# Eight sums of the projection stage moved to ScalarE and GpSimd, and eight more tiles read already transposed

## What was changed

Three things are edited, all in the first stage.

1. The sums of the eight odd tiles 5, 7, ... 19 (`BY_POOL`) leave VectorE. ScalarE scales the PSUM bank by `ra` into one of two buffers of `ch` (`scale_sums`), and GpSimd adds that to the tile (`add_scaled`). TensorE's next use of the bank waits for ScalarE, SP's store of the tile for GpSimd.
2. The statistics of tiles 21 and 23 go from ScalarE to VectorE (`ON_ACT`).
3. Tiles 12 to 31 instead of 20 to 31 are read from the second layout. The twelve places are kept and eight of them used twice: at steps 15, 16, 21 and 22 SP loads two columns each, after a wait for the split of the tile that had the place. The transposes of tiles 12 to 19 are gone.

```diff
-ON_ACT = (6, 8, 10, 18, 20, 21, 22, 23, 24, 25, 26, 27)
+ON_ACT = (6, 8, 10, 18, 20, 22, 24, 25, 26, 27)
...
+BY_POOL = tuple(range(5, 20, 2))
+BY_DVE = tuple(t for t in range(NT) if t not in BY_POOL)
+ND = len(BY_DVE)
...
-HOSTED = tuple(range(20, NT))
+HOSTED = tuple(range(12, NT))
+PLACES = 12
...
-            q = 1 + u // K
+            q = (2, 3, 1, 2, 3)[u // K]
...
+        def wait_read(engine, t):
+
+            if t in BY_POOL:
+                engine.wait_ge(sums_scaled, BY_POOL.index(t) + 1)
+            else:
+                engine.wait_ge(acc_read, BY_DVE.index(t) + 1)
...
-                wait_apart(sp, acc_read, t + 1)
+                if t in BY_POOL:
+                    wait_apart(sp, pool_added, BY_POOL.index(t) + 1)
+                else:
+                    wait_apart(sp, acc_read, BY_DVE.index(t) + 1)
                 sp.dma_start(x1_dram[t // TI, :, t % TI, :], x1(t)).then_inc(x1_stored[t % SR], 16)
...
-                if 5 <= t < 5 + len(HOSTED) // 2:
-                    for u in (2 * (t - 5), 2 * (t - 5) + 1):
+                if 5 <= t < 5 + PLACES // 2 or t in (15, 16, 21, 22):
+                    n = t - 5 if t < 15 else t - 9 if t < 21 else t - 13
+                    for u in (2 * n, 2 * n + 1):
+                        if u >= PLACES:
+                            wait_apart(sp, x_lo, HOSTED[u - PLACES] + 1)
                         sp.dma_start(columns(HOSTED[u]), x_cols[HOSTED[u], :, :]).then_inc(cols_loaded[u], 16)
...
                 if t == 22:
+                    wait_apart(sp, pool_added, len(BY_POOL))
                     load_high_half(NA, 0)
...
-                    wait_apart(sp, x_lo, HOSTED[K])
+                    wait_apart(sp, x_lo, HOSTED[3 * K])
...
-            wait_apart(sp, x_lo, HOSTED[2 * K])
+            wait_apart(sp, x_lo, HOSTED[4 * K])
...
+            def add_scaled(t):
+                n = BY_POOL.index(t)
+                pool.wait_ge(sums_scaled, n + 1)
+                pool.tensor_tensor(xa(t), xa(t), ch[:, n % 2, :], ALU.add).then_inc(pool_added, 1)
+
             for t in range(NT):
+                if t - 1 in BY_POOL:
+                    add_scaled(t - 1)
...
+            def scale_sums(t):
+
+                n = BY_POOL.index(t)
+                act.wait_ge(h_used, t + 1)
+                act.wait_ge(ra_ready, t + 1)
+                if n >= 2:
+                    act.wait_ge(pool_added, n - 1)
+                u = t % XR
+                act.activation(ch[:, n % 2, :], p_bank[t % 3][:], ACT.Copy, scale=ra[:, u:u + 1]).then_inc(sums_scaled, 1)
...
                 if 2 <= t < NT - 2:
                     tile_high(t + 2)
+                if t - 1 in BY_POOL:
+                    scale_sums(t - 1)
...
                 if t >= 3:
-                    pe.wait_ge(acc_read, t - 2)
+                    wait_read(pe, t - 3)
...
-                if t > 0:
+                if t > 0 and t - 1 in BY_DVE:
                     tile_add(t - 1)
```

More of the change, by code:

```diff
@@ L319, in xattn_ffn @@
         acc_read = sem("acc_read")
+        sums_scaled = sem("sums_scaled")
+        pool_added = sem("pool_added")
         w_hi_done = sem("w_hi_done")
@@ L488, in group @@
                 for i in range(TI):
-                    wait_apart(sp, acc_read, NT + TI * g + i + 1)
+                    wait_apart(sp, acc_read, ND + TI * g + i + 1)
                     sp.dma_start(out_v[g, :, i, :], x_cur[:, i, :]).then_inc(out_stored, 16)
@@ L990, in _ @@
                 project(t)
-            pe.wait_ge(acc_read, NT - 2)
+            pe.wait_ge(acc_read, ND - 2)
             pe.wait_ge(block_ready, NA)
@@ L1012, in ffn2 @@
                 if m == 0:
-                    pe.wait_ge(acc_read, NT + TI * g)
+                    pe.wait_ge(acc_read, ND + TI * g)
                 if m < 12:
```

## The program it belongs to

```
n  = layernorm(x);  h = rmsnorm(n) * g_res
h  = h @ W_in.T + b_in                          # 4096x512 by 512x512
p  = rmsnorm(ctx) * g_init                      # 3202 rows, first 512 columns used
s  = scan over the rows of p:  s[i] = a * s[i-1] + u[i]
x1 = x + (s[plug] + h)                          # plug: a row number for each row of x, from the mask
y  = gelu(layernorm(x1) @ w1 + b1) @ w2 + b2    # 512 -> 2048 -> 512
out = x1 + y
```

## The kernel as it stood

| | |
|---|---|
| median of 3 runs | 832.13 us (831.93 to 834.19) |
| profiled execution, own time | 834.93 us |
| its span, first to last instruction | 833.2 us |
| TensorE busy in the span | 822.3 us, 99% |
| VectorE, ScalarE, GpSimd busy | 315.9, 294.0, 258.0 us |
| granted TensorE clock | 1.00 of full speed |

### Its profile

One profiled execution on the slowest core, in us unless ns is written; L12 is line 12 of the kernel. 1 busy time (PEld: TensorE's weight loads), 2 busy tenths in 40 slices (PEclk: granted clock), 3 DMA queues, 4 the chain that ended last, 5 costly groups with the idle time before them and its releaser, 6 DMA issues.

```text
span 833.2 us, 10703 instructions
## 1 busy us (share of the span) xinstructions
PE 822.3 (99%) x3722; PEld 675.9 (81%) x3722; DVE 315.9 (38%) x513; ACT 294.0 (35%) x542; POOL 258.0 (31%) x238
## 2 busy tenths in 40 slices
PE   7999999999999999999999999999999999999998
PEld 5877878788888888888888888888888888888886
DVE  5899852665141423233332423143113411241112
ACT  5668446422622253224422262222222222222221
POOL 2254659940633035301630062305300250011000
PEclk9999999999999999999999999999999999999999
DMA  9988994260236022602233113302300240010001
GB/s 227 281 263 282 291 301 153 89 163 22 68 102 160 0 76 88 167 7 74 72 113 80 50 58 103 50 0 101 51 1 1 79 72 0 0 50 1 1 0 51
DMA packets 39057, 78.11 MB, mean 94 GB/s; under 512 B 6369, under 2 KB 6369, under 8 KB 37265
## 3 DMA queue, kind: packets, MB, share of 16 engines
q1 hardware_dynamic: 30052, 65.95, 24.3%
q0 software_dynamic: 4608, 8.39, 6.4%
q10 hardware_dynamic: 4368, 3.42, 1.5%
HBM read 51.02 MB, written 22.84 MB: 89 GB/s over the span
## 4 chain that ended last, share of the span: by engine, by line
PE 81%; POOL 7%; DVE 4%; DMA 3%; issue 2%; SPq 1%; ACT 1%; ACTq 0%; POOLq 0%; DVEq 0%
PE acc L889 13%; PE acc L890 13%; PE acc L891 13%; PE h_bank L889 13%; PE h_bank L890 13%; PE h_bank L891 13%; DMA xa_odd<-in_x_dram 2%; POOL w_lo L545 2%; PE t_bank L948 2%; POOL x_cur L651 1%; POOL x_next L577 1%; DMA scan_table<-cl_next 1%; POOL cl L564 1%; POOL w_lo L551 1%; DVE h_lo L1070 1%
## 5 line engine op out<-in xcount | busy, mean ns | idle before, releaser
L1303 DVE TENSOR_TENSOR h_lo<-g_f,h_hi 128x512 fp32r<-128x512 f32 x128 | 101.1, 790 | 432.1 <-ACT g_f L826 432.1
L824 ACT ACTIVATE h_hi<-h_bank,b_c 128x512 fp32r<-128x512 f32 x128 | 87.9, 687 | 429.5 <-PE h_bank L891 425.9
L889 PE MATMUL h_bank<-xt_hi,w_hi 128*128 128x512 f32 x512 | 199.9, 390 | 0.6 <-POOL w_lo L545 0.6
L889 PE MATMUL acc<-w_hi,h_hi 128*128 128x512 f32 x512 | 199.8, 390 | 0.0
L891 PE MATMUL h_bank<-xt_hi,w_lo 128*128 128x512 f32 x512 | 199.3, 389 | 0.0
L890 PE MATMUL h_bank<-xt_lo,w_hi 128*128 128x512 f32 x512 | 199.2, 389 | 0.0
L891 PE MATMUL acc<-w_hi,h_lo 128*128 128x512 f32 x512 | 199.2, 389 | 0.0
L890 PE MATMUL acc<-w_lo,h_hi 128*128 128x512 f32 x512 | 199.2, 389 | 0.0
L889 PEld LDWEIGHTS h_bank<-xt_hi,w_hi 128*128 128x128 f32 x512 | 96.1, 188 | 20.7 <-issue 1.0
L891 PEld LDWEIGHTS h_bank<-xt_hi,w_lo 128*128 128x128 f32 x512 | 96.1, 188 | 20.0
L891 PEld LDWEIGHTS acc<-w_hi,h_lo 128*128 128x128 f32 x512 | 96.1, 188 | 20.0
(11 more groups left out here) (168 smaller groups left out, 701.1 us busy)
## 6 DMA issues: line engine op xcount, KB each, us to landing
out_dram<-x_cur SPq DMA_DIRECT2D x32, 256.0 KB, 2.1
x_next<-x_part SPq DMA_DIRECT2D x7, 1024.0 KB, 5.0
w_raw<-in_L_ffn_w_dram SPq DMA_DIRECT2D x6, 1024.0 KB, 9.0
scan_table<-cl SPq DMA_DIRECT2D x6, 896.0 KB
ch<-in_ctx_dram SPq DMA_DIRECT2D x20, 256.0 KB, 2.9
cl<-in_ctx_dram SPq DMA_DIRECT2D x5, 1024.0 KB
xa_odd<-in_x_dram SPq DMA_DIRECT2D x16, 256.0 KB, 7.3
x_part<-xa_odd SPq DMA_DIRECT2D x16, 256.0 KB, 3.9
```

What stands on the lines that cost most here:

```text
L824: act.activation(h_hi[:, m % HB, :], h_bank[m % 2][:], ACT.Gelu, bias=b1_c[:, m:m + 1])
L889: nc.tensor.matmul(dst, a_hi, b_hi, start=first, stop=False)
L1303: dve.tensor_tensor(h_lo[:, m % HB, :], g_f32[:], h_hi[:, m % HB, :].bitcast(F32), ALU.subtract).then_inc(h_split, 1)
```

## Measured

New time over old: 1.0093, so slower.

The changed kernel took 840.43 us in the median of 5 runs (838.81 to 841.17), the kernel before 832.10 beside it: ratio 1.0093, 95% interval 1.0076 to 1.011. It is slower, by 8.3 us between the medians (7.7 us by the ratio). The profiled execution took 840.45 us with a span of 838.7.

A forecast was written before the change was run, and what follows sets the result against it. Bound by TensorE's string of tiles and the chain through `add_carry` to `n_rows`, arriving together. Steps gave 4.6 to 6.7 us later; +4.8 taken on 832.13 made 836.9 us, own range 834.8 to 838.8, 8 in 10 830.8 to 841.0.

The forecast's parts named there:

- The places named at the end of the prediction: Signs of slower: `add_carry` ending at 88 to 91 us, `rc_next` after 65, `h_lo` waits, `n_rows` transposes at 114 to 117.
- the walk: Follows the first stage through `rc_next`, tile 17's split and the last `add_carry`, which comes 4.6 to 6.7 us later.
- Step 1: Up to `rc_next` (64.10 us): tile 11's sum on GpSimd and stopped VectorE instructions make it 1.0 to 2.5 us later.
- Step 2: From `rc_next` to VectorE's split of tile 17: one more ScalarE scaling, +0.65 when late; split 2.1 to 3.1 us later.
- Step 3: From tile 17's split to the end of `add_carry`: four to five hits by GpSimd products, together 2.5 to 3.6 us more.
- Without cost: The eight further column transfers land in time at no cost; if this cover goes, one landing of 5.1 us.
- SP's order: SP's second table store stands behind tile 17's store; free, as GpSimd ends that sum before `add_carry` ends.
- 25.5 us to `n_rows` fixed: From the end of `add_carry` to `n_rows`, 25.5 us of waits in sequence that the change leaves alone.
- faster: Rival: hits before `add_carry` stay short, the chain comes 3.7 us earlier, 828.4 us; chance 0.13.
- draw: Rival: seven added products before `add_carry` cost VectorE 0.43 us each, net -0.7, 831.4 us; chance 0.17.
- Transfers on top: Rival: columns of tiles 24 to 31 make the table store wait, +3.3 us more, 840.2 us; chance 0.08.
- The two waits of TensorE (1.2 us): TensorE idle for VectorE's `h_lo` at 50.11 and 57.73 us, counted in the 4.0 us TensorE alone could gain.

The follow-up runs named there:

- columns_alone: Kernel before with only tiles 12 to 31 read from the second layout, no sums moved, statistics as before: 836.29 us, ratio 1.0034.
- store_first: Changed kernel with SP's second table store ahead of the store and load that stood before it: 840.30 us, ratio 1.0086.
- small_add: Changed kernel with GpSimd adding only 4 of each odd tile's 512 columns, all instructions, waits and transfers kept: 835.01 us, ratio 1.0027.
- columns_early: columns_alone with the column loads of tiles 24 to 27 two steps earlier on SP: 834.77 us, ratio 1.0029.
- three_moves: Kernel before with columns for tiles 16 to 31, GpSimd's bias additions in VectorE's PSUM stretches, and its first `rb` earlier: 832.12 us, ratio 0.9989.
- memset_add: Changed kernel with two GpSimd zero fills in place of each odd tile's addition: 837.21 us, ratio 1.0049.

## Review

### Why the prediction was right, and where it was not

Slower was right, and the mechanism: VectorE's instructions with both operands in SBUF stop for GpSimd's products, those out of PSUM don't, and VectorE loses more than the eight sums it sheds. The places named at the end of the prediction show it: `add_carry` done at 89.13, `rc_next` at 66.26, TensorE's waits for `h_lo` around tiles 19 to 21, its transposes at 115.49. Of the instructions that were to be stopped most were: two pairs of scan rows (1.2 us each), the counting instructions (0.8 us each) and five of the eight splits of tiles 12 to 19 (1.0 to 1.4 us; three kept 0.66 to 0.69). The size was not right: 8.3 us against 4.8, outside the forecast's own range (to 838.8) and inside the whole one. Taking +4.8, near the low end of the walk's 4.6 to 6.7, made the miss larger; the block was done 7.4 to 8.5 us later (54.80 us from the split of tile 8 on, against 47.38 and 46.35), more than the walk's high end.

- **Step 1 failed on size.** `rc_next` was to come 1.0 to 2.5 us later. Counted from the split of tile 8 it came at 31.9 us, where the two profiles of before have 27.6 and 26.6: 4.3 to 5.3 us later. GpSimd's scales of tiles 12 to 15, which wait for VectorE, began 1.6 to 2.6 us later, where the walk had -0.3 to +1.2. From there to `rc_next` it took 7.66 us, not 4.94, 2.7 more, where the walk had only the sum of tile 11 (1.3): it let GpSimd's own instructions run at bare length, and VectorE's scan rows and splits stop them too.
- **Step 2 held.** From `rc_next` to the split of tile 17 it is 5.94 us, where it was 5.29: +0.65, as predicted for a late `rc_next`.
- **Step 3 held.** To the end of `add_carry` it is 16.93 against 14.47 us, +2.5, the low end of 2.5 to 3.6.
- **"Without cost" was wrong for the columns.** columns_alone costs 0.34%, 2.8 us. Its splits that leave PSUM are stopped and `add_carry` is done 2 to 3 us later; behind it the loads stretch the way from store to gather by 3.3 to 3.5 us. In the changed kernel that way is as before (7.49 us), so there the transfers cost nothing on it. The prediction had those splits as things that can be hit, and priced hits by the products that the change adds. But GpSimd's older products hit them as well.
- **SP's order was called free** because GpSimd's sum of tile 17 would end ahead of `add_carry`. It did (86.2 against 89.1), yet SP was still busy with what stood in front and issued the store 1.2 us late. store_first shows 0.35 us of it at `n_rows` and nothing sure in the time.
- **"25.5 us to `n_rows` fixed" held:** 25.8 us from the end of `add_carry` in the changed kernel, 25.5 and 24.8 before.
- **The rivals.** The hits did not stay short (faster) and were not cheap (draw): one product costs VectorE 1.0 to 1.1 us where scan rows show it. *Transfers on top* gives almost the measured time, 840.2, for another reason than its own: the way from store to gather is 7.49 us in the changed kernel, where `add_carry` is late anyway. Among the kernels with the loads at steps 15 and 16 it grew only where `add_carry` came earlier (columns_alone, small_add), and undoing it (columns_early) brought no time that could be told.

The profiled execution of before, on which the walk stood, began the first stage late; the differences by stretch above don't depend on it, beyond the 1 us by which the two profiles differ. The two waits of TensorE (1.2 us) that the prediction counted as time to be won are missing from the second profile (0.07 us idle). Why the two profiles of before differ by 1 us between the splits of tiles 8 and 13 was not tried.

### What to carry to other kernels

Before work goes from VectorE to GpSimd, list VectorE's instructions by where their operands lie: those with two operands in SBUF and GpSimd's reading instructions stop each other here, in both directions, so moving a sum out of PSUM to GpSimd makes 0.66 us of harmless work into a product of 1.3 us that delays both engines. The same list speaks against moving an operand from PSUM to SBUF to spare TensorE where a GpSimd product stands beside it. And look first whether the engine to be relieved sets the time: with TensorE idle for 0.07 of 72 us, taking 1.3 us of stops away from VectorE gave nothing. A kernel that also takes the transposes of four tiles from TensorE (three_moves) came out 0.9 us faster, at the edge of what these runs can tell.

### What the runs showed of the hardware beyond what was expected

The stop holds for GpSimd's smallest instructions: one on 4 numbers a row took 1.92 us, as long as VectorE's one-hots beside it. GpSimd's timeline in small_add, then VectorE's:

```profile
64.06 1.92 POOL L625 TENSOR_TENSOR xa_odd<-xa_odd,ch 128x4 f32<-128x4 f32 x1 [2.55 <-ACT ch L769]
```

```profile
64.05 1.88 DVE L1199 TENSOR_TENSOR oh_p<-pos_p,iota_p 128x1664 bf16<-128x1664 f32 x1
```

GpSimd's fills of 128x512 were not stopped: all sixteen took 0.52 to 0.55 us. They stopped none of VectorE's instructions with two operands, but they did stop small ones with one operand (1.00 and 1.16 us, under memset_add). A product stops these as well: in the kernel before, a `TENSOR_SCALAR` on 26 numbers a row at 39.12 took 1.15 us beside the product of 38.91, where its like ahead of it took 0.18. The statistics, which also read one operand from SBUF, kept their 0.69 us (84.92 in the changed kernel, beside the sum of 84.92). So the prediction's wording, all operands in SBUF, is too wide for the statistics, and two operands, as above, too narrow for these small ones; what decides among instructions with one operand was not tried.
